# The second norm's variance taken from ScalarE squares, with root and gelu one batch later

## What was changed

In the last stage the mean and variance of `h2` are no longer taken by VectorE's `bn_stats` and `bn_aggr`. A spare node column of `w_out` (`MEANX`) is filled so that the mix gives the mean of the block's output; with the residual's stored mean it makes `mean_neg`. ScalarE squares `h2 + mean_neg` with a row sum (`dev_sum`), VectorE turns it into `var4`, and GpSimd takes the root one iteration later, behind the next `gy` product. ScalarE's gelu of a batch also comes one iteration later, in front of the `coefT` copy of the batch before it.

```diff
+MEANX = NODEX - 1
...
-    BIAS_STEP = 13
+    BIAS_STEP = 14
...
             def step4(i, s, turn, on):
                 if on(-2):
                     gated(i + 2, s, turn + 2)
+                if on(1):
+                    pool.wait_ge(var_ready, i)
+                    nc.gpsimd.tensor_tensor(rstd4[1 - s][:, :], var4[:, :], half_neg[:, 0:QUAD], ALU.pow).then_inc(rstd_ready, 1)
                 if on(-1):
                     nodes_of_h(i + 1, 1 - s, turn + s + 1)
                 if on(0):
                     for k in range(VISITS):
-                        if k == 4:
-                            pool.wait_ge(var_ready, i + 1)
-                            nc.gpsimd.tensor_tensor(rstd4[s][:, :], var4[:, :], half_neg[:, 0:QUAD], ALU.pow).then_inc(rstd_ready, 1)
                         walk(i, s, k)
...
                 if on(1):
                     b = i - 1
+                    act_e.wait_ge(rstd_ready, b + 1)
+                    wait(act_e, coef_ready, b - 1)
+                    for q in range(QUAD):
+                        nc.scalar.activation(gel[1 - s][:, q, :], logit[1 - s][:, q, :], ACT.Gelu,
+                                             scale=rstd4[1 - s][:, q:q + 1]).then_inc(gel_ready, 1)
+                if on(2):
+                    b = i - 2
                     act_e.wait_ge(coefT_in_psum, b + 1)
                     wait(act_e, node_in_psum, 2 * b)
                     nc.scalar.activation(coefT[:, :], ps[:, 4, 0:128], ACT.Copy).then_inc(coefT_ready, 1)
                 if on(-2):
-                    hold(act_e, h2_ready, 2 * i + 2)
+                    hold(act_e, mean_ready, i + 1)
                     hold(act_e, lgh_ready, i + 1)
                     load_h(act_e, i + 2, s)
                 if on(0):
-                    act_e.wait_ge(logit_ready, i + 1)
-                    act_e.wait_ge(rstd_ready, i + 1)
-                    wait(act_e, coef_ready, i - 1)
+                    act_e.wait_ge(mean_ready, i + 1)
+                    wait(act_e, var_ready, i - 1)
                     for q in range(QUAD):
-                        nc.scalar.activation(gel[s][:, q, :], logit[s][:, q, :], ACT.Gelu,
-                                             scale=rstd4[s][:, q:q + 1]).then_inc(gel_ready, 1)
-
-            batches(act_e, step4, 1)
+                        if q > 1:
+                            wait(act_e, dev_ready, QUAD * i + q - 1)
+                        nc.scalar.activation(ps[:, 5, 256 * (q % 2):256 * (q % 2) + DIM], h2[s][:, q, :], ACT.Square, bias=mean_neg[s][:, q:q + 1],
+                                             accum_out=dev_sum[s][:, q:q + 1]).then_inc(dev_ready, 1)
+
+            batches(act_e, step4, 2)
...
+            own(nc.vector.memset(node_inT[:, :, MEANX:NODEX], 1.0 / DIM))
...
-                between(0)
...
-                between(1)
...
+                if on(1):
+                    dve.wait_ge(dev_ready, QUAD * i)
+                    wait(dve, rstd_ready, i - 1)
+                    nc.vector.tensor_scalar(var4[:, :], dev_sum[1 - s][:, :], 1.0 / DIM, LN_EPS, ALU.mult, ALU.add).then_inc(var_ready, 1)
...
-                def statistics(k):
-
-                    if on(0):
-                        if k == 0:
-                            dve.wait_ge(h2_ready, 2 * i + 2)
-                        for q in (2 * k, 2 * k + 1):
-                            ins = nc.vector.bn_stats(bn4[:, q, :], h2[s][:, q, :])
-                        if k == 1:
-                            ins.then_inc(stat_step, 1)
-
+                    dve.wait_ge(logit_ready, i + 1)
+                    wait(dve, dev_ready, QUAD * (i - 1))
+                    nc.vector.scalar_tensor_tensor(mean_neg[s][:, :], logit[s][:, :, MEANX], -1.0, hb[s][:, :, DIM],
+                                                   ALU.mult, ALU.subtract).then_inc(mean_ready, 1)
                 if on(1):
-                    coefficients(i - 1, 1 - s, statistics)
-                else:
-                    statistics(0)
-                    statistics(1)
-                if on(0):
-                    hold(dve, stat_step, 2 * i + 1)
-                    for q in range(QUAD):
-                        ins = nc.vector.bn_aggr(mv4[:, q, :], bn4[:, q, :])
-                    ins.then_inc(stat_step, 1)
-                    dve.wait_ge(stat_step, 2 * i + 2)
-                    wait(dve, rstd_ready, i)
-                    nc.vector.tensor_scalar(var4[:, :], mv4[:, :, 1], LN_EPS, None, ALU.add).then_inc(var_ready, 1)
+                    coefficients(i - 1, 1 - s)
```

More of the change, by code:

```diff
@@ L215, in build @@
     uT = [r4.take(f"uT{s}", [HALF + 1, 2, QUAD * 128]) for s in range(2)]
-    bn4 = r4.take("bn4", [128, QUAD, 6])
-    mv4 = r4.take("mv4", [128, QUAD, 2])
+    mean_neg = [r4.take(f"mean_neg{s}", [128, QUAD]) for s in range(2)]
+    dev_sum = [r4.take(f"dev_sum{s}", [128, QUAD]) for s in range(2)]
     var4 = r4.take("var4", [128, QUAD])
@@ L283, in build @@
         S("y_ready"), S("yT_in_psum"), S("u_ready"), S("mix_in_psum"), S("h2_ready"))
-    var_ready, rstd_ready = S("var_ready"), S("rstd_ready")
+    var_ready, rstd_ready, mean_ready, dev_ready = S("var_ready"), S("rstd_ready"), S("mean_ready"), S("dev_ready")
     raw_ready = S("raw_ready")
@@ L699, in step4 @@
                     for k in range(VISITS):
-                        if k == 4:
-                            pool.wait_ge(var_ready, i + 1)
-                            nc.gpsimd.tensor_tensor(rstd4[s][:, :], var4[:, :], half_neg[:, 0:QUAD], ALU.pow).then_inc(rstd_ready, 1)
                         walk(i, s, k)
-            batches(pool, step4, 0)
+            batches(pool, step4, 1)
         @block.scalar
@@ L1112, in _ @@
             dve.wait_ge(tree_set, 4)
-            stat_step, act_step = S("stat_step"), S("act_step")
+            act_step = S("act_step")
             def add_short(i, s, loads):
@@ L1130, in add_h, with coefficients @@
                                         h2[s][:, 2 * k:2 * k + 2, :], ALU.add).then_inc(out_ready, 1)
-            def coefficients(b, s, between):
+            def coefficients(b, s):
                 dve.wait_ge(gel_ready, QUAD * (b + 1))
```

## The program it belongs to

```python
def _layernorm(x, axis=-1, eps=1e-05):
    m = jnp.mean(x, axis=axis, keepdims=True)
    v = jnp.var(x, axis=axis, keepdims=True)
    return (x - m) / jnp.sqrt(v + eps)
...
h = _L0_tok_ref(x, ...)                                   # 128 images x 196 tokens x 192
h = jnp.concatenate([cls, h], axis=1)                     # 197 tokens
h = h + _L0_attn_ref(_layernorm(h, axis=-1), ...)         # ends in (y + x_short) @ w_out + b_out
h = h + _L0_ffn_ref(_layernorm(h, axis=-1), weights_in, weights_out)
...
# _L0_ffn_ref: 21 nodes; the walk of 10 steps goes by the sign of a node's logit,
all_logits = jnp.einsum('bsd,nd->bsn', inputs, weights_in)
new_idx = clip(2 * sel + 1 + (logits > 0), 0, max_index)
act = jax.nn.gelu(logits, approximate=False)              # logit 0 in the first place
coeff = jnp.einsum('dbs,dbsn->bsn', act, onehot)
return jnp.einsum('bsn,nd->bsd', coeff, weights_out)
```

## Where the time went without the edit

| what | value |
|---|---|
| time, median of 3 runs | 1828.24 us (1822.3 to 1833.55) |
| span of the profiled execution | 1818.9 us |
| its time over the whole span: PE, DVE, ACT, POOL busy | 90%, 70%, 48%, 26% |
| last stage | about 1460 to 1819 us |
| 1620 to 1680 us: PE, DVE, ACT, POOL busy | 51.09, 51.62, 12.63, 43.15 us of 60 |
| 1620 to 1680 us: granted TensorE clock, DMA share, GB/s | 1.00, 0.77, 240 |
| 1805 to 1807 us: PE busy, granted clock | 0.38 us of 2, 1.00 |
| idle of POOL before the walk (L679), 1500 to 1740 us | 45.8 us in 35 batches, until DVE coef L1147 |
| idle of ACT before coefT (L837), same window | 151.4 us in 35 batches, until PE L1398 |

### Profiler output for the unedited kernel

How to read it: one execution, slowest core, us unless ns; L and a number is a source line. 1 busy time by engine, 2 the same in 40 slices (tenths; PEclk the granted TensorE clock), 3 DMA queues, 4 the chain that set the end, 5 groups by cost and what they waited for, 6 DMA issues and landing times.

```text
span 1818.9 us, 34513 instructions
## 1 busy us (share of the span) xinstructions
PE 1632.4 (90%) x10462; PEld 1500.1 (82%) x10462; DVE 1281.7 (70%) x2993; ACT 873.4 (48%) x1725; POOL 478.4 (26%) x645
## 2 busy tenths in 40 slices
PE   5299999999999998999999999998777778888887
PEld 4299999999999998899999999997766666666665
DVE  2469998888898898876776776774111168888887
ACT  0187777777777777555555555553101112122121
POOL 0023333333232333200000000000000057677675
PEclk9599999999999999899999999999999989999998
DMA  5952444343434341454444454454999978777774
GB/s 160 287 199 88 176 176 180 133 178 151 172 152 175 144 167 62 143 199 153 153 164 153 150 166 152 150 169 134 249 250 251 244 201 243 244 235 242 247 238 146
DMA packets 176607, 330.86 MB, mean 182 GB/s; under 512 B 11225, under 2 KB 81853, under 8 KB 174623
## 3 DMA queue, kind: packets, MB, share of 16 engines
q1 hardware_dynamic: 168863, 309.48, 52.8%
q10 hardware_dynamic: 7680, 20.65, 3.8%
HBM read 222.77 MB, written 106.63 MB: 181 GB/s over the span
## 4 chain that ended last, share of the span: by engine, by line
PE 72%; DMA 11%; issue 4%; DVE 4%; POOL 4%; SPq 3%; ACT 1%; DVEq 0%; POOLq 0%; ACTq 0%
PE psum L1248 15%; PE psum L1236 9%; PE psum L1251 9%; PE psum L1275 9%; PE psum L1277 9%; PE psum L1276 9%; DMA src<-x_proj 7%; PE psum L1386 4%; PE psum L1289 2%; POOL gy L660 2%; PE psum L1403 2%; PE psum L1372 1%; DMA band<-zeros 1%; PE psum L1339 1%; DMA sh<-x_short 1%
## 5 line engine op out<-in xcount | busy, mean ns | idle before, releaser
L1248 PE MATMUL psum<-wf_parts,xT_hi 128*128 128x388 f32 x1568 | 327.1, 351 | 0.8 <-ACT xT_hi L727 0.8
L1248 PEld LDWEIGHTS psum<-wf_parts,xT_hi 128*128 128x128 f32 x1568 | 268.6, 190 | 1.2 <-ACT xT_hi L727 1.2
L941 DVE TENSOR_TENSOR xT_lo<-psum,xT_hi 128x1024 fp32r<-128x1024 f32 x196 | 238.0, 1214 | 34.1 <-ACT xT_hi L727 34.0
L1275 PE MATMUL psum<-win_hi,xn_hi 96*128 96x384 f32 (+3 forms) x800 | 249.1, 311 | 0.4 <-DVE xn_lo L1053 0.4
L1236 PE MATMUL psum<-ident,patch 128*128 128x128 f32 x1568 | 207.1, 276 | 47.2 <-DVE patch L352 47.0
L1277 PE MATMUL psum<-win_hi,xn_lo 96*128 96x384 f32 (+3 forms) x800 | 246.0, 307 | 0.0
L1276 PE MATMUL psum<-win_lo,xn_hi 96*128 96x384 f32 (+3 forms) x800 | 244.5, 306 | 0.0
L727 ACT ACTIVATE xT_hi<-psum 128x1024 fp32r<-128x1024 f32 x196 | 200.9, 1025 | 71.8 <-PE psum L1236 71.7
L1236 PEld LDWEIGHTS psum<-ident,patch 128*128 128x128 f32 x1568 | 171.5, 142 | 51.2 <-issue 36.2
L1251 PE MATMUL psum<-wf_parts,xT_lo 128*128 128x194 f32 x1568 | 203.9, 272 | 0.0
L1251 PEld LDWEIGHTS psum<-wf_parts,xT_lo 128*128 128x128 f32 x1568 | 203.7, 192 | 0.0
(11 more groups left out here) (141 smaller groups left out, 2986.3 us busy)
## 6 DMA issues: line engine op xcount, KB each, us to landing
band<-in_x SPq DMA_DIRECT2D x12, 6048.0 KB, 20.6
toep<-padded_filter SPq DMA_DIRECT2D x48, 540.8 KB
gates<-gate SPq DMA_DIRECT2D x50, 448.0 KB, 2.5
gy<-gates SPq DMA_DIRECT2D x50, 448.0 KB, 4.3
hin<-h_tokens SPq DMA_DIRECT2D x50, 390.0 KB, 3.5
x_short<-short SPq DMA_DIRECT2D x50, 384.0 KB, 4.0
x_proj<-proj SPq DMA_DIRECT2D x100, 192.0 KB, 2.1
sh<-x_short SPq DMA_DIRECT2D x50, 384.0 KB, 5.3
```

Of the source, the lines that this page charges most:

```text
L941: nc.vector.tensor_tensor(xT_lo[ww % 2][:, :, :].rearrange("p c b -> p (c b)"), ps[:, k:k + 2, :].rearrange("p k b -> p (k b)"), xT_hi[ww ...
L1248: nc.tensor.matmul(o, hi[:, c, :], wf_parts[:, c, :], start=(c == 0), stop=False)
L1275: nc.tensor.matmul(o, ah, bh, start=(hf == 0), stop=False)
```

## Forecast, written ahead of the run

The last stage was taken as bound by a loop of waits, which the change makes run once per batch: 1828 + 229 (longer loop) + 38 (lower clock) is 2095 us; predicted 2090 us, 8 in 10 between 2040 and 2175.

## Measured

Run time went up by 17.8%.

The changed kernel takes 2154.52 us (median of 4 runs, 2150.92 to 2157.05) against 1825.27 us for the kernel before in the same runs: a ratio of 1.178 (95% interval 1.172 to 1.184), slower by 329 us. The span of its profiled execution is 2154.7 us. The forecast was 2090 us, with a range of 2040 to 2175.

A forecast was written before the change was run, and what follows sets the result against it.

The forecast's parts named there:

- The step that the last stage was bound by a loop and not by an engine: Last stage: a loop of waits, 13.64 us from one `gy` product to the next but one, 6.82 us a batch.
- The length of the new loop: Last stage: from `gy` through root, gelus, `coefT` copy to next `gy`, once per batch, 11.6 us against 6.82.
- The forecast's part without the clock: Whole kernel: 1828 us plus 229 us, from 4.8 us more in each of some 48 last-stage batches.
- The clock term: Node and mix matmuls in the loop, slowed by a lower granted clock: 0.8 us a batch, 38 us in all.
- The quarter: Share counted of the up to 3 us a batch that node and mix matmuls would lose at clock 0.50.
- What moving the statistics brings: Last-stage chain: 0.53 us a batch of VectorE statistics gone, about 0.25 us added for the new mean.
- The way in which I might have been wrong: ScalarE's copy not holding TensorE, root and gelu early enough: near 1800 us; faster by over 1% had chance 0.03.

## Afterwards

### Why the prediction was right, and which term of it was too small

**The main cause.** On ScalarE the change puts the four gelus of batch i-1 in front of the `coefT` copy of batch i-2, and the root that these gelus need behind the next `gy` product on GpSimd. The copy lets the node matmuls go, these the second mix, this `h2`, the logits and the coefficients, these the walk, and only behind the walk comes the next `gy` product with the root behind it. All engines then run one after the other, once around per batch: a batch takes 13.66 us where it took 6.82. Of these 6.84 us more, 4.5 are the loop at the full clock, and 2.4 are TensorE's matmuls at half the clock behind the pause that the loop gives it. The runs show it from both sides. With that one copy put back in front of the gelus, and everything else of the change kept, the kernel took 1852.8 us instead of 2154.5 (1.010 of the kernel before instead of 1.178). With the order alone, and the old statistics on VectorE, it took 2157.7 us, the full loss.

**The step that the last stage was bound by a loop and not by an engine** was right. The chain of waits before had one `gy` product per 13.64 us and two batches; afterwards it has one per 13.66 us and one batch. TensorE was busy for 85% of the stage before and for about 60% after, in the same number of instructions; the forecast had it idle for about half of each batch, and it was 40%.

**The length of the new loop**, summed from rows of the kernel before as 11.6 us at the full clock, was right to 0.3 us: with TensorE's pause filled by matmuls of no use, and so with a granted clock of 1.00, a batch took 11.3 us and the kernel 2038.5 us (two runs, 2028.9 and 2048.1). The forecast's part without the clock, 1828 + 229 = 2057 us, is 19 us above that. Part of the 0.3 us is the new mean, put at 0.25 us and standing in the chain with 0.1.

**The clock term was too small**, and this left the forecast of 2090 us (the sum gave 2095) 65 us short: the clock term lacked 75 us, and the length of the loop gave some 14 too many. I had counted a quarter of the up to 3 us that node and mix matmuls would lose at half the clock, 0.8 us a batch. The trace shows it: in one batch TensorE pauses from about 1805.4 to 1810.7 us, the granted clock falls to 0.50 meanwhile, and the node matmuls take 2.92 instead of 1.55 us, the second mix 2.52 instead of 1.53, 2.36 us together. In 48 batches that is 113 us, where the run with the pause filled was 116 us faster than the changed kernel. The quarter was a guess at how often the clock would be down, while the loop brings the same pause in front of the same matmuls every time. The Trainium skill, TensorE: Matmul & The Clock Gate, section "HAM oscillation — how this bites in real kernels", tells of a kernel that waits once in each tile, falls to half the clock in that wait and begins every tile slow. By that rule the matmuls behind the pause were to be charged in every batch, and not in a quarter of them; the trace agrees: none of the 200 records of node matmuls took less than 844 ns, where the median before was 486. It was 2.4 and not 3 us a batch because the clock was back at 1.00 shortly before the second mix ended. The pieces balance: 6.84 us more per batch in 48 batches are 328 us, of 329 measured, though the 48 is an estimate and the fit to 1 us is partly luck.

**What moving the statistics brings** I had put at 0.53 us a batch of `bn_stats` gone from the chain, less a quarter us for the mean. The runs give no gain. With the statistics moved, root and gelu early and the squares in front of the copy, the kernel took 1839.9 us, 1.010 (1.007 to 1.014) of the kernel before. Its chain goes round in 7.0 us against 6.82, over mean, the issue of a load, squares (1.9 us), copy, node matmuls, second mix, `h2`, logits and mean; in some 48 batches that is 10 of the 16 us lost. VectorE is relieved of work, but ScalarE's squares now stand between the mean and the copy that TensorE waits for. For the main result this term was of no weight: with the late root and gelu and the copy behind them, the kernel took 2157.7 us with the old statistics and 2154.5 with the new.

**The way in which I might have been wrong**, with the copy not holding TensorE and a time near 1800 us, did not come about: the node matmuls waited for the copy in every batch, 5.5 us on average, against 0.5 before.

**Not settled.** Whether the changed kernel with the copy first could get below the kernel before by taking the squares out of the way of the copy as well was not tried. Its remaining 0.010 has the squares in its chain, which goes round in 7.2 us, but no run takes the squares away and keeps the late root and gelu with the copy first, so how the 0.010 is shared between them stays open.

### What to carry to other kernels

In a software pipeline over several engines the place of an instruction in an engine's program order is a dependency like any semaphore. Before moving one a batch later, follow the chain from it through every engine back to itself, and divide its length by the batches that one turn advances: a small copy behind a late instruction took a chain from two batches per turn to one. Where a new loop leaves TensorE a pause that it did not have, charge every matmul behind the pause at the clock that the profile shows after such a pause, each time, until the profile shows the clock back, and not in a part of the turns.

### What the runs showed of the hardware that was not expected

- The added work made the kernel faster: about 4.0 us more of matmuls in each pause of TensorE took 116 us off 2154.5, since the granted clock stayed at 1.00.
- ScalarE's square of 128x192 with a row sum comes in two instructions, 409 and 187 ns; the next square starts before the reading of the sum has ended, so that four take 1.9 us from the first start to the last end.
- The fall of the clock and its return both came late: in the batch looked at, TensorE stopped at about 1805.4 us, and the clock was still 1.00 up to 1808 and 0.50 from 1809; TensorE went on at 1810.7, and the clock was 0.50 up to 1815 and 1.00 from 1816.
